# Non-local block: the projection of g in three split fp32r products from the second group on

## What was changed

The weight w_g is split in the head into w_g_hi (ScalarE) and w_g_lo (GpSimd). From group 1 on, the g projection of each tile uses three fp32r products, x_hi with w_g_lo, x_lo with w_g_hi and x_hi with w_g_hi, in place of one fp32 product. Group 0 keeps the fp32 product.

```diff
+        w_g_hi = sb("w_g_hi", [P, KC, CI], f32r)
+        w_g_lo = sb("w_g_lo", [P, KC, CI], f32r)
...
+                parts = ((x_hi, w_g_lo), (x_lo, w_g_hi), (x_hi, w_g_hi))
+                if G == 0:
+                    parts = ((x_of(0), w_g),)
+                if G == 1:
+                    pe.wait_ge(w_g_ready, 1)
                 for t in range(tiles_of(G)):
-                    for k in range(KC):
-                        last = nc.tensor.matmul(into[:, BANK + t * CI:BANK + (t + 1) * CI],
-                                                x_of(G)[:, k, t * P:(t + 1) * P], w_g[:, k, :],
-                                                start=k == 0, stop=k == KC - 1)
+                    for i, (stationary, moving) in enumerate(parts):
+                        for k in range(KC):
+                            last = nc.tensor.matmul(into[:, BANK + t * CI:BANK + (t + 1) * CI],
+                                                    stationary[:, k, t * P:(t + 1) * P], moving[:, k, :],
+                                                    start=i == 0 and k == 0, stop=i == len(parts) - 1 and k == KC - 1)
...
             round_x(1)
+            nc.scalar.activation(w_g_hi[:, :, :], w_g[:, :, :], ACT.Copy).then_inc(w_g_hi_ready, 1)
             act.wait_ge(output_weights_in, 32)
...
             x_part(1)
+            pool.wait_ge(w_g_hi_ready, 1)
+            nc.gpsimd.tensor_tensor(w_g_lo[:, :, :], w_g[:, :, :], w_g_hi[:, :, :].bitcast(f32),
+                                    ALU.subtract).then_inc(w_g_ready, 1)
             pool.wait_ge(w_out_hi_ready, 1)
```

More of the change, by code:

```diff
@@ L165, in build_non_local_block @@
         w_phi_ready = sem("w_phi_ready")
+        w_g_hi_ready = sem("w_g_hi_ready")
+        w_g_ready = sem("w_g_ready")
         stage_in = [sem(f"stage_in{i}") for i in range(STAGES)]
```

## What the kernel has to compute

```python
g_x     = proj(x, g_w, g_b).reshape(b, CI, n).transpose(0, 2, 1)        # (b, n, CI)
theta_x = proj(x, theta_w, theta_b).reshape(b, CI, n).transpose(0, 2, 1)
phi_x   = proj(x, phi_w, phi_b).reshape(b, CI, n)
f = jnp.einsum('bnc,bcm->bnm', theta_x, phi_x)
y = jnp.einsum('bnm,bmc->bnc', softmax(f, axis=1), g_x)
out = proj(y, W_w, W_b) + x                                             # proj is a 1x1 convolution
```

## Baseline

| | before |
|---|---|
| time, median of three runs | 1887.44 us |
| the profiled execution's own time | 1889.93 us |
| its span in the trace | 1888.0 us |
| PE busy | 1873.8 us (99%) |
| PEld (weight loads) busy | 1561.6 us (83%) |
| VectorE, GpSimd, ScalarE busy | 88%, 84%, 70% |
| granted TensorE clock, mean | 0.998 |
| chain of waits that ended last | PE 97% of the span |
| of it the g projection, line 676 | 2% |

### Profiler output for the unedited kernel

The page is one execution under the profiler, slowest core; times in us unless marked ns, Lnnn a source line. Parts: engine busy times, 40 slices in busy tenths (PEclk is TensorE's granted clock), DMA queues, the critical chain, the costliest instruction groups (busy, mean ns, idle before and its releaser), DMA issues.

```text
span 1888.0 us, 23365 instructions
## 1 busy us (share of the span) xinstructions
PE 1873.8 (99%) x8709; PEld 1561.6 (83%) x8709; DVE 1652.5 (88%) x2483; ACT 1325.8 (70%) x904; POOL 1594.5 (84%) x555
## 2 busy tenths in 40 slices
PE   9999999999999999999999999999999999999998
PEld 8788888888888888888788888888888888888886
DVE  6888988989889889889688988988988988988987
ACT  5767767767777677677546767767767767767773
POOL 3989889889889889889658988988988988988886
PEclk9999999999999999999999999999999999999999
DMA  6000000000000000000470000000000000000006
GB/s 215 12 12 1 11 12 1 12 12 0 12 12 1 12 12 1 12 12 0 151 227 12 1 12 12 1 12 12 1 12 12 1 12 12 1 12 6 1 18 261
DMA packets 30512, 54.26 MB, mean 29 GB/s; under 512 B 2240, under 2 KB 20288, under 8 KB 30400
## 3 DMA queue, kind: packets, MB, share of 16 engines
q1 hardware_dynamic: 30112, 52.66, 8.4%
q10 hardware_dynamic: 288, 0.10, 0.0%
HBM read 39.65 MB, written 13.11 MB: 28 GB/s over the span
## 4 chain that ended last, share of the span: by engine, by line
PE 97%; DMA 1%; DVE 1%; POOL 0%; issue 0%; ACT 0%; SPq 0%; DVEq 0%
PE y_pair L657 45%; PE pair L657 44%; PE pair L676 2%; PE pair L672 2%; PE pair L802 1%; DMA out_dram<-stage 1%; POOL probs_lo L1033 0%; PE y_pair L802 0%; PE pair L722 0%; PE y_pair L817 0%; PE pair L701 0%; PE y_pair L832 0%; DVE residual L1140 0%; PE pair L728 0%; PE y_pair L823 0%
## 5 line engine op out<-in xcount | busy, mean ns | idle before, releaser
L1033 POOL TENSOR_TENSOR probs_lo<-scores,probs_hi 128x2048 fp32r<-128x2048 f32 (+3 forms) x398 | 1441.0, 3645 | 231.3 <-ACT probs_hi L859 231.2
L1180 DVE TENSOR_SCALAR_CACHE_REDUCE scores<-pair 128x1024 f32<-128x1024 f32 (+1 forms) x692 | 767.9, 1110 | 77.3 <-PE pair L657 2.1
L1192 DVE TENSOR_TENSOR y_sum<-y_pair,y_sum 128x1024 f32<-128x1024 f32 (+1 forms) x682 | 757.7, 1111 | 57.5 <-PE y_pair L657 8.0
L859 ACT ACTIVATE probs_hi<-scores 128x2048 fp32r<-128x2048 f32 (+3 forms) x399 | 608.4, 1527 | 263.2 <-PE y_pair L657 260.1
L896 ACT ACTIVATE scores<-scores,neg_max 128x6400 f32<-128x6400 f32 x99 | 560.2, 5658 | 57.2 <-DVE neg_max L1200 57.2
L657 PE MATMUL y_pair<-probs_hi,g_lo 128*128 128x512 f32 (+1 forms) x1279 | 396.4, 385 | 4.4 <-DVE probs_lo L1150 2.3
L657 PE MATMUL pair<-theta_hi,phi_lo 128*128 128x512 f32 (+1 forms) x1293 | 396.7, 382 | 2.3 <-DVE scores L1180 2.2
L657 PE MATMUL pair<-theta_lo,phi_hi 128*128 128x512 f32 (+1 forms) x1293 | 395.8, 381 | 0.0
L657 PE MATMUL pair<-theta_hi,phi_hi 128*128 128x512 f32 (+1 forms) x1293 | 395.7, 381 | 0.0
L657 PE MATMUL y_pair<-probs_lo,g_hi 128*128 128x512 f32 (+1 forms) x1285 | 394.6, 382 | 0.0
L657 PE MATMUL y_pair<-probs_hi,g_hi 128*128 128x512 f32 (+1 forms) x1279 | 392.1, 382 | 0.0
(11 more groups left out here) (142 smaller groups left out, 769.0 us busy)
## 6 DMA issues: line engine op xcount, KB each, us to landing
stage<-in_x_dram SPq DMA_DIRECT2D x38, 400.0 KB, 4.2
x_group<-in_x_dram SPq DMA_DIRECT2D x24, 512.0 KB, 3.7
out_dram<-stage SPq DMA_DIRECT2D x16, 400.0 KB, 4.8
residual<-in_x_dram SPq DMA_DIRECT2D x8, 800.0 KB, 9.7
out_dram<-residual SPq DMA_DIRECT2D x7, 800.0 KB, 3.5
early<-in_x_dram SPq DMA_DIRECT2D x8, 400.0 KB, 8.6
late<-in_x_dram SPq DMA_DIRECT2D x2, 400.0 KB, 9.2
out_dram<-residual SPq DMA_DIRECT2D x1, 400.0 KB, 3.9
```

Of the source, the lines that this page charges most:

```text
L859: nc.scalar.activation(probs_hi_of(U, first, last), scores_part(U, first, last), ACT.Copy).then_inc(hi_ready, 1)
L1033: nc.gpsimd.tensor_tensor(probs_lo_of(U, first, last), scores_part(U, first, last), probs_hi_of(U, first, last).bitcast(f32), ALU.subtract ...
L1180: nc.vector.tensor_scalar(scores_part(T, start(j), end(j)), made[:, 0:end(j) - start(j)], 0.0, None, ALU.add, ALU.max, accum_out=step_max[ ...
L1192: added = nc.vector.tensor_tensor(columns_of(y_sum, j), products_of, columns_of(y_sum, j), ALU.add)
```

## On the chip

Slower: a run takes 1.2% more time than it did.

| | before | after |
|---|---|---|
| time, median | 1887.33 us (4 runs, 1885.98 to 1890.22) | 1909.78 us (4 runs, 1909.32 to 1910.48) |
| the profiled execution's own time | 1889.93 us | 1910.01 us |
| its span | 1888.0 us | 1908.2 us |
| PE busy | 1873.8 us | 1896.0 us |
| matmul records | 8709 | 8905 |

The kernel is slower by 22.45 us from median to median. The ratio over the runs is 1.0115, or 21.7 us, with a 95% interval of 1.0103 to 1.0126, or 19 to 24 us.

A forecast was written before the change was run, and what follows sets the result against it. TensorE, 99% busy, was taken to bound the kernel. 98 tiles at 0.22 us more gave 22 us, the splits nothing, slack perhaps some tenths back; written down as 20.5 us more, 1908 us, range 1891 to 1912 us.

The forecast's parts named there:

- TensorE bounds the kernel, and what the projection costs goes into the time almost one for one.: Where the change acts TensorE is 99% busy, no other engine above 88%, so projection gains or losses reach the time.
- An fp32 matmul runs in two passes of 0.106 us.: g projection before: 16 records for 8 fp32 matmuls of four tiles take 1.70 us, or 0.425 us a tile.
- The 0.108 us between matmuls of 200 columns is the floor that the weight load sets, so 128 columns cost the same.: fp32r matmuls at the kernel's end lie 0.108 us apart, though 200 columns need 83 ns; the same expected at 128.
- Six matmuls against four passes, 0.22 us a tile, 22 us in all.: g projection, groups 1 to 25: a tile costs 0.65 us instead of 0.425 us; 98 tiles give 22 us.
- The splits of w_g are free.: In the head: 0.40 us on ScalarE and 0.74 us on GpSimd, with 4.59 and 8.21 us idle right behind.
- Slack gives back some tenths.: A slightly longer period gives the other engines slack, which may give back some tenths of a microsecond.
- The strongest other way: g projection: 128 columns cost 78 down to about 65 ns, 0.39 us a tile, ending about 1884 us; no separate chance.

## Looking back

### Why the prediction was right

The forecast was 1908 us (1891 to 1912); measured were 1909.78 us against 1887.33 us before. The cause of the loss is the number of weight loads on a saturated TensorE: the split g projection has 24 matmuls for a group of four tiles where the fp32 one had 16 passes, each with a load of 128 weight columns, and that load holds it 0.112 us from the next; the 128 fp32r columns stream within that time. A group went from 1.70 to 2.63 us, which makes 22.8 us over 24.5 groups of four tiles; the kernel lost 22.45 us (95% interval 19 to 24 us).

- "TensorE bounds the kernel, and what the projection costs goes into the time almost one for one." Right. PE busy rose by 22.2 us and the time by 22.45 us. VectorE and ScalarE wait 21 us longer for the projection, in slack that they had; no new wait of PE came of it.
- "An fp32 matmul runs in two passes of 0.106 us." The count is right; the size is a little low. From start to start it is 0.112 us inside a row. The row's length by its count gives less, since the next product's first matmul follows the last pass by some 0.03 us only: 1.70 us is 0.09 us less than 16 x 0.112 us. The row after the change is shortened too, by 0.06 us (2.63 us for 24 x 0.112 us), so all but 0.03 us of this cancels in the difference.
- "The 0.108 us between matmuls of 200 columns is the floor that the weight load sets, so 128 columns cost the same." Right, and it was the step on which all hung; only the size was a little low, 0.112 us instead of 0.108 us, a mean of five distances of which the first was 0.10 us and the others 0.11 us. With 64 columns streamed instead of 128 the distance stayed at 0.112 us and the kernel took 1910.97 us, as slow as the change. With 64 weight columns instead of 128 and all 128 columns streamed it fell to 0.060 us, and the kernel took 1880.34 us beside 1889.10 us for the kernel before on the same chip. In its section "LDWEIGHTS (loading the stationary operand)" the page "TensorE: Matmul & The Clock Gate" of the Trainium skill gives a load as its columns divided by 1.2, in ns, which makes 107 ns for 128 columns and 53 ns for 64, as estimates. The trace agrees within 5 ns for 128 columns, at 112 ns from matmul to matmul; the 60 ns with 64 columns are an upper bound for that load, since all 128 columns streamed in them.
- "Six matmuls against four passes, 0.22 us a tile, 22 us in all." Right: 0.93 us a group is 0.23 us a tile. With one of the three products left out, so that fp32r matmuls and fp32 passes are equal in number, the kernel took 1890.58 us, 1.5 us above the kernel before on the same chip, with a 95% interval of 0 to 0.2%. A little beside the count is left, then: the 16 fp32r matmuls took 1.74 us where the 16 passes took 1.70 us.
- "The splits of w_g are free." Right. With w_g split in the head and the products left in fp32 the kernel took 1888.92 us beside 1889.10 us.
- "Slack gives back some tenths." Not shown. The sum of 22 us was written down as 20.5 us in the end, 1.5 us less where some tenths had been argued. PE's wait for drained scores shrank from 2.2 to 1.4 us, but it was 0.8 us in the kernel that only splits w_g and keeps the fp32 products, so it moves by itself. From the second group's projection to the last matmul the profiled executions differ by 22.15 us, so nearly the whole sum arrived; the interval of the times, 19 to 24 us, does not decide it. The discount of 1.5 us is most of the distance between 1908 and 1909.78 us.
- The strongest other way, "no floor, but streaming plus 0.025 us, some 1884 us", would have needed the distance to follow the streamed columns. It did not: 64 and 128 of them give the same 0.112 us. In its section "Back-to-back issue gap" the same page of the Trainium skill has about 81 ns for each matmul of 128 columns in a stream of loads and matmuls. By that a tile would have cost 0.49 us, as an estimate. The trace has 112 ns for fp32r, and the measurement decides.

Why did the fp32 product not cost more to begin with? A pass of it is bound twice at this size. With 64 streamed columns its row still took 1.70 us, so the stream alone does not hold it. With 64 weight columns the distance inside the row fell only from 0.112 to 0.109 us, and fp32 passes of 400 columns lie 0.335 us apart, which makes 0.107 us for 128: that is its stream, as long as the load. At 128 columns three fp32r matmuls therefore stand against two fp32 passes of equal price, and the split form can only lose. At 512 columns an fp32r matmul is 0.227 us from its neighbour, twice the load, and there the stream counts.

### What to carry to other kernels

Where every matmul loads new 128-column weights, price it by the larger of the load (0.112 us here) and the stream, not by the stream alone. Between 64 and 200 fp32r columns the price was flat at about 0.11 us; at 400 columns it was 0.18 us and at 512 columns 0.227 us. An exact fp32 product of 128 streamed columns was two such prices and its three-way split was three, so the split lost. Where the streamed rows are long it should pay: at 400 columns three fp32r matmuls are 3 x 0.18 = 0.54 us and two fp32 passes 2 x 0.335 = 0.67 us, an estimate from distances in the kernel before; no run made that trade. To price a form that the kernel does not have yet, look for the nearest short matmuls in its own trace and ask whether their distance exceeds their columns at the granted clock: if it does, a floor is seen, and fewer columns will not go under it.

### What the runs showed of the hardware

- The load of 128 fp32r weight columns holds the distance at 0.112 us, one of 64 columns at 0.060 us or less; 128 fp32r columns stream in 0.060 us or less. The granted clock was 0.997 to 1.000 of 2.4 GHz in these runs.
- An fp32 pass of 128 streamed columns needs 0.112 us with 128 weight columns and still 0.109 us with 64. At 400 streamed columns an fp32 pass takes 0.335 us and an fp32r matmul 0.18 us.
- Unexpected: an fp32 product with 64 weight columns, half of the work left out, made the kernel 8 us slower (1896.60 us, ratio 1.0041, 95% interval 1.0026 to 1.0056). The weight loads at both edges of its row no longer followed the load before them at once: 0.35 us without a load in front of it and 0.17 us behind. With fp32r weights of 64 columns nothing of the kind was seen. The cause stays open.
